# Six fixed blocks of expert work without tables, and own terms added behind a block's last group, in a graph network with a mixture of experts

## What was changed

Six blocks (three of expert 0, three of expert 1) become fixed: they hold rows of the first 16 tiles only, their places in the row table are constants, their weights are loaded ahead of the other six experts' and used from where they land, without a copy. The row table's first three blocks of these two experts are filled with empty rows at the start, and after the first four blocks the next free place of the two experts is moved behind them. TensorE takes the first product of the first of them ahead of the last tile's transpose, gate and placing, and the rest right behind. The tables count the remaining blocks. SyncE's queue issues the eight fills that two queues shared. The six blocks' PSUM banks and buffers move. In the graph layers, VectorE sets the diagonal by one operation, the count it holds having been taken once in the first layer, so that the adjacency group waits for the diagonal alone; the own terms are made apart and their products run behind the last group of each block.

```diff
...
+HEXP = 2
+HEAD = HEXP * UB
+HT = 4
...
-    BLOCKS = -(-(2 * N + E * (P - 1)) // (P * UB)) * UB
+    BLOCKS = -(-(2 * N + HEAD * P + E * (P - 1)) // (P * UB)) * UB
...
+        def where(m, c):
+            if isinstance(m, int) and m * UB + c < HEAD:
+                return m * UB + c, head_in[m * UB + c], 16
+            return c % UB, block_in[c % UB], m * 16 + (c // UB - 1) * 16
+        def expert_of(engine, m, c):
+            if isinstance(m, int) and m * UB + c < HEAD:
+                return (m * UB + c) // UB
+            return engine.value_load(block_expert_i[0:1, ds(m * UB + c, 1)], min_val=0, max_val=E - 1)
...
+            for e in range(HEXP):
+                sp.dma_start(rows_d[e * RB * P:(e * RB + UB) * P, :].rearrange("(b p) r -> p b r", p=P),
+                             fill[:, :].rearrange("p (b r) -> p b r", b=1).to_broadcast([P, UB, RW])).then_inc(fill_put, 16)
...
+            def load_weights(es):
+                sp.dma_start(we1[:, es, :, :].rearrange("p e k n -> p (e k) n"),
+                             W1[es, :, :].rearrange("e (k p) n -> p (e k) n", p=P)).then_inc(expert1_in, 16)
+                sp.dma_start(we2[:, es, :, :].rearrange("p e k n -> p (e k) n"),
+                             W2[es, :, :].rearrange("e (k p) n -> p (e k) n", p=P)).then_inc(expert2_in, 16)
+            def load_block(m, c):
+                u, landed, _ = where(m, c)
+                if isinstance(m, int):
+                    pos = (c // UB) * RB + c % UB
+                    sp.dma_start(xb[:, u, :], rows_d[pos * P:pos * P + P, :]).then_inc(landed, 16)
+                    return
+                pos = sp.value_load(block_pos_i[0:1, ds(m * UB + c, 1)], min_val=0, max_val=E * RB)
+                sp.wait_ge(bx_turned, m * UB + (c + 1 - UB))
+                sp.wait_ge(dest_made, m * UB + (c + 1 - UB))
+                sp.dma_start(xb[:, u, :], rows_d.rearrange("(b p) r -> b p r", p=P)[ds(pos, 1), :, :]
+                             .rearrange("b p r -> (b p) r")).then_inc(landed, 16)
+            sp.wait_ge(ring_used, group_of(1, BLKS - 1, 2))
+            load_weights(slice(0, HEXP))
             put_residual(BLKS - 2)
-            sp.wait_ge(ring_used, group_of(1, BLKS - 1, 2))
-            sp.dma_start(we1[:, :, :, :].rearrange("p e k n -> p (e k) n"),
-                         W1.rearrange("e (k p) n -> p (e k) n", p=P)).then_inc(expert1_in, 16)
             sp.wait_ge(ring_used, group_of(1, BLKS - 1, 4))
...
-            sp.dma_start(we2[:, :, :, :].rearrange("p e k n -> p (e k) n"),
-                         W2.rearrange("e (k p) n -> p (e k) n", p=P)).then_inc(expert2_in, 16)
             sp.dma_start(b2_all[:, :, :].rearrange("p e d -> p (e d)"),
                          b2.rearrange("e d -> (e d)").rearrange("(a n) -> a n", a=1).to_broadcast([P, E * D])).then_inc(bias2_in, 16)
+            sp.wait_ge(ring_used, group_of(1, BLKS - 1, QG))
+            for k in range(2):
+                sp.wait_ge(scattered[k], 16 * 2 * sum(len(tiles_of(b)) for b in range(k, HT, 2)))
+            for c in range(HEAD):
+                load_block(0, c)
+            load_weights(slice(HEXP, E))
             put_residual(BLKS - 1)
-
-            def load_block(m, c):
-                u = c % UB
-                pos = sp.value_load(block_pos_i[0:1, ds(m * UB + c, 1)], min_val=0, max_val=E * RB)
-                if c >= UB:
-                    sp.wait_ge(bx_turned, m * UB + (c + 1 - UB))
-                    sp.wait_ge(dest_made, m * UB + (c + 1 - UB))
-                sp.dma_start(xb[:, u, :], rows_d.rearrange("(b p) r -> b p r", p=P)[ds(pos, 1), :, :]
-                             .rearrange("b p r -> (b p) r")).then_inc(block_in[u], 16)
-
-            fill_ends(sp, range(0, E // 2))
+            fill_ends(sp, range(E))
             middle = middle_turns(sp)
             for k in range(2):
                 sp.wait_ge(scattered[k], 16 * 2 * sum(len(tiles_of(b)) for b in range(k, BLKS, 2)))
-            sp.wait_ge(fill_put, 16 * (E + 1))
-            for u in range(UB):
-                load_block(0, u)
-            with sp.Fori(0, middle + 1) as m:
+            sp.wait_ge(fill_put, 16 * (E + 1 + HEXP))
+            with sp.Fori(1, middle + 1) as m:
...
+            last_residual()
             take_x(0, 0)
+            root(BLKS - 1)
+            take_turned(BLKS - 1)
             take_x(0, 1)
             gelu(0, 0)
-            for c in range(UB):
+            for c in range(2 * UB - 1):
                 take_x(0, c + 2)
                 gelu(0, c + 1)
-            with act.Fori(0, middle) as m:
+            middle = middle_turns(act)
+            take_x(0, 2 * UB + 1)
+            gelu(0, 2 * UB)
+            with act.Fori(1, middle) as m:
...
-                at_end = (L, b) == (0, 0)
-                if at_end:
-                    pe.wait_ge(first_diag, BW)
-                elif diag_of(b, q):
-                    pe.wait_ge(own_made, own_upto[L, b, q])
-
-                def own_rest(j, last):
-                    for f in range(F):
-                        mm = pe.matmul(bank[base + f][:, j * P:j * P + P], own_of(L, b)[:, j, f * P:f * P + P], ident_r[:, :],
-                                       start=False, stop=last)
-                    return mm
-
+                if diag_of(b, q):
+                    pe.wait_ge(diag_made, own_upto[L, b, q])
                 for s in range(q * SG, q * SG + SG):
-                    mine = s in tiles_of(b) and not at_end
                     for k in range(2):
                         for f in range(F):
-                            last = s == TILES - 1 and k == 1 and not mine and not at_end
                             to, of = bank[base + f], pieces[:, s, k, f * P:f * P + P]
                             moving = (ring_of(g)[:, :, s % SG, :] if w == BW * P else ring_of(g)[:, 0, s % SG, 0:P])
-                            mm = pe.matmul(to[:, 0:w], of, moving, start=(s == 0 and k == 0), stop=last)
-                    if mine:
-                        mm = own_rest(s - b * BW, s == TILES - 1)
-                if at_end and q == QG - 1:
-                    pe.wait_ge(own_made, BW)
-                    for j in range(BW):
-                        mm = own_rest(j, j == BW - 1)
+                            mm = pe.matmul(to[:, 0:w], of, moving, start=(s == 0 and k == 0), stop=False)
+                if q == QG - 1:
+                    pe.wait_ge(own_made, own_upto[L, b, q])
+                    for j in range(len(tiles_of(b))):
+                        for f in range(F):
+                            mm = pe.matmul(bank[base + f][:, j * P:j * P + P], own_of(L, b)[:, j, f * P:f * P + P], ident_r[:, :],
+                                           start=False, stop=j == len(tiles_of(b)) - 1)
                 mm.then_inc(ring_used, 1)
...
-            turn_rows(b + 1)
-            gate(b + 1)
-            place(b + 1)
...
             def first_product(m, c):
                 u = c % UB
                 pe.wait_ge(bx_out, m * UB + (c + 1))
-                pe.wait_ge(w_copied, m * UB + (c + 1))
+                fixed = isinstance(m, int) and c < HEAD
+                if not fixed:
+                    pe.wait_ge(w_copied, m * UB + (c + 1))
                 if c >= UB:
                     pe.wait_ge(bg_out, m * (UB * KH) + (c + 1 - UB) * KH)
                 for q in range(KH):
                     for k in range(KD):
-                        mm = pe.matmul(bank[u][:, q * P:q * P + P], w_now[u][:, k, q * P:q * P + P], xbT[:, k, :],
+                        of = we1[:, c // UB, k, q * P:q * P + P] if fixed else w_now[u][:, k, q * P:q * P + P]
...
-            middle = middle_turns(pe)
-            pe.wait_ge(expert2_in, 16)
+            pe.wait_ge(expert1_in, 16)
             turn_x(0, 0)
             first_product(0, 0)
             turn_x(0, 1)
-            for c in range(UB):
+            turn_rows(BLKS - 1)
+            gate(BLKS - 1)
+            place(BLKS - 1)
+            pe.wait_ge(expert2_in, 16)
+            pe.wait_ge(slots_made, BLKS)
+            for c in range(2 * UB - 1):
                 step(0, c)
-            with pe.Fori(0, middle) as m:
+            middle = middle_turns(pe)
+            pe.wait_ge(expert2_in, 32)
+            step(0, 2 * UB - 1)
+            with pe.Fori(1, middle) as m:
...
-            def own_term(L, b, j, t):
-
-                pieces, to = (xp, gp)[L], own_of(L, b)[:, j, :]
-                small = own_lo[L][:, :]
-                then(v.tensor_scalar(small, pieces[:, t, 1, :].bitcast(F32), lo_c[:, t:t + 1], None, ALU.mult))
-                v.scalar_tensor_tensor(out=to, in0=pieces[:, t, 0, :].bitcast(F32), scalar=lo_c[:, t:t + 1], in1=small,
-                                       op0=ALU.mult, op1=ALU.add).then_inc(own_made, 1)
+            def own_terms(L, b):
+                for j, t in enumerate(tiles_of(b)):
+                    if L == 1 and staged_slot(t) is not None:
+                        v.wait_ge(gp_in[t // SG], 16)
```

(154 more changed lines are left out.)

12 lines of the change are left out of this document (4 added, 8 removed).

## The program it belongs to

```python
def _gin_agg(h, src, dst, eps, n_nodes):
    agg = jax.ops.segment_sum(h[src], dst, num_segments=n_nodes)
    return (1.0 + eps) * h + agg
h = _gin_agg(x, src, dst, eps1, n); h = relu(h @ W1a + b1a); h = relu(h @ W1b + b1b)
h = _gin_agg(h, src, dst, eps2, n); h = relu(h @ W2a + b2a); out = h @ W2b + b2b
...
_, idx = jax.lax.top_k(x @ Wg + bg, K)          # K = 2 of E = 8
mask = jax.nn.one_hot(idx, E).sum(axis=-2)
h = gelu(einsum('td,edh->teh', xf, W1) + b1[None]); y = einsum('teh,ehd->ted', h, W2) + b2[None]
out = einsum('ted,te->td', y, mf)
```

## Where the time went without the edit

| | before |
|---|---|
| median of three runs | 1227.05 us (1226.75 to 1228.31) |
| the profiled execution | 1227.51 us, span 1225.5 us |
| TensorE busy | 1083.9 us (88% of the span) |
| VectorE, ScalarE, GpSimd busy | 501.7, 343.4, 187.1 us |
| mean granted TensorE clock | 0.964 |

### Profiler output for the unedited kernel

How to read it: one execution, slowest core, us unless ns; L and a number is a source line. 1 busy time by engine, 2 the same in 40 slices (tenths; PEclk the granted TensorE clock), 3 DMA queues, 4 the chain that set the end, 5 groups by cost and what they waited for, 6 DMA issues and landing times.

```text
span 1225.5 us, 17208 instructions
## 1 busy us (share of the span) xinstructions
PE 1083.9 (88%) x5071; PEld 795.9 (65%) x5072; DVE 501.7 (41%) x1252; ACT 343.4 (28%) x641; POOL 187.1 (15%) x170
## 2 busy tenths in 40 slices
PE   4666666699999999999798999999999919999996
PEld 1323333475656556565577888888888719999995
DVE  7999999720302020200305242322414443333331
ACT  2888788711111110211010000000000104344432
POOL 1004300000000000000004020202021133444443
PEclk9998999899999999999899999999999959999998
DMA  8257554762423233322664353434343683444442
GB/s 227 118 210 300 215 215 196 255 226 90 163 89 130 86 129 137 129 102 65 228 256 179 110 178 124 164 103 163 128 139 107 217 251 55 69 67 69 69 69 28
DMA packets 82568, 179.31 MB, mean 146 GB/s; under 512 B 13170, under 2 KB 52027, under 8 KB 82261
## 3 DMA queue, kind: packets, MB, share of 16 engines
q1 hardware_dynamic: 69350, 159.46, 37.5%
q0 software_dynamic: 12144, 18.61, 7.5%
q10 hardware_dynamic: 1023, 0.53, 0.2%
HBM read 114.63 MB, written 64.61 MB: 146 GB/s over the span
## 4 chain that ended last, share of the span: by engine, by line
PE 71%; DMA 10%; DVE 9%; issue 5%; ACT 3%; SPq 0%; DVEq 0%; POOL 0%; POOLq 0%; ACTq 0%
PE psum L783 33%; PE psum L805 7%; DMA out_dram<-yb,dest_i 7%; PE psum L815 6%; PE psum L950 5%; PE psum L754 4%; PE psum L961 4%; PE psum L855 4%; PE psum L797 4%; DVE pick_m L1075 3%; DMA ring<-a_d 2%; DVE pick_s L1075 2%; ACT strip L609 2%; ACT psum L591 1%; PE psum L772 1%
## 5 line engine op out<-in xcount | busy, mean ns | idle before, releaser
L783 PE MATMUL psum<-ring,gp 128*128 128x512 f32 x1200 | 287.4, 396 | 10.4 <-ACT aT L627 6.9
L783 PEld LDWEIGHTS psum<-ring,gp 128*128 128x128 f32 x1200 | 225.0, 190 | 56.5 <-ACT aT L627 7.0
L754 PE MATMUL psum<-pick_m,pick_s 128*128 128x400 f16 x616 | 130.0, 357 | 72.2 <-DVE pick_m L1075 28.0
L783 PE MATMUL psum<-ring,xp 128*128 128x512 f32 (+1 forms) x680 | 160.6, 388 | 0.0
L754 PEld LDWEIGHTS psum<-pick_m,pick_s 128*128 128x128 f16 x616 | 62.8, 102 | 139.2 <-issue 116.2
L1075 DVE TENSOR_TENSOR pick_m<-key,col_h 128x2800 f16<-128x2800 f16 x88 | 142.9, 1624 | 0.0
L783 PEld LDWEIGHTS psum<-ring,xp 128*128 128x128 f32 x680 | 119.6, 189 | 32.0 <-issue 11.6
L950 PEld LDWEIGHTS psum<-xbT,w_now 128*128 128x128 f32 x864 | 107.1, 195 | 4.9 <-ACT xbT L691 2.2
L950 PE MATMUL psum<-xbT,w_now 128*128 128x128 f32 x864 | 107.8, 279 | 1.4 <-DVE w_now L1315 0.9
L545 POOL DMA_INDIRECT out_dram<-yb,dest_i x54 | 84.8, 1570 | 138.4 <-DMA out_dram<-yb,dest_i 103.7
L961 PE MATMUL psum<-we,hbT 128*128 x432 | 102.0, 379 | 0.0
(11 more groups left out here) (197 smaller groups left out, 887.7 us busy)
## 6 DMA issues: line engine op xcount, KB each, us to landing
ring<-a_d SPq DMA_DIRECT2D x59, 1280.0 KB, 5.8
a_d<-strip SPq DMA_DIRECT2D x55, 640.0 KB, 3.0
we<-in_L_ffn_W_dram SPq DMA_DIRECT2D x2, 4096.0 KB, 21.1
xb<-rows_d SPq DMA_DIRECT2D x54, 128.5 KB, 2.1
g_d<-g_st POOLq DMA_DIRECT2D x11, 512.0 KB, 2.9
a_d<-strip SPq DMA_DIRECT2D x1, 3200.0 KB, 11.0
ring<-a_d SPq DMA_DIRECT2D x10, 320.0 KB, 3.4
xp_f<-in_x_dram SPq DMA_DIRECT2D x1, 3072.0 KB
```

The costliest lines, as they stand in the source:

```text
L754: pe.matmul(psum[:, ds(off, MC)], pick_s[h][:, k, :], pick_m[h][:, k, :], start=False, stop=False, skip_group_check=True).then_inc(items_d ...
L783: mm = pe.matmul(to[:, 0:w], of, moving, start=(s == 0 and k == 0), stop=last)
```

## On the chip

The kernel now needs 2.8% less time.

| | before | after |
|---|---|---|
| median | 1227.68 us (1226.75 to 1230.32, 4 runs) | 1193.74 us (1193.04 to 1195.36, 4 runs) |
| ratio to before, with its 95% interval | | 0.9724 (0.9713 to 0.9736) |
| span of the profiled execution | 1225.5 us | 1192.2 us |
| TensorE busy | 1083.9 us | 1078.4 us |
| mean granted TensorE clock | 0.964 | 0.972 |

The change makes the kernel 33.9 us shorter. The forecast was 1207 us, about 20 us shorter: the way is right, the size is not.

The account below looks back on a forecast made before the run. TensorE was taken to set the pace from the first layer's sums to the end; 16 + 4 - 1 + 3 = 22 us gave 1205 us, stated as 1207 us for small losses. No range was given; the strongest slower case was about 1248 us.

Parts of the forecast that it names:

- filling the hole ahead of the experts: Between the last tile's placing and the first expert block: six blocks needing no tables fill TensorE's 18.2 us wait; 16 us come out.
- the own terms of the graph layers: Graph layers: TensorE's two waits for an own term, 3.5 and 1.1 us, mostly go, as VectorE has spare time: 3 us.
- 2 us of their sum were kept back for losses: Head loads queueing behind weights lose a little: 1207 us said instead of 1205 us.
- 2 us for the last slots: In the hole ahead of the experts: the blocks' steps still wait for the last tile's slots, so about 2 us stay.
- what runs ahead under the wait for the last tile's norm: Ahead of the experts: the first block's transposes and cold first product run under that wait, worth 4 us.
- fills that come late: Fill issued later, from one queue: expected hidden by six blocks from about 992 to 1015 us; 1 us off for the rest.
- The case for slower: Second layer: own terms made at one place, 5 to 6 us exposed at each of six blocks, plus padding: about 1248 us.
- a further turn of three blocks: Experts, within the slower case: padding makes one more turn of three blocks needed, 11 us.

## Review

### Why the prediction was wrong: the own terms were worth 15.5 us, not 3

The kernel went from 1227.68 to 1193.74 us, 33.9 us less; 1207 us were forecast. The forecast had two terms: 19 us from filling the hole ahead of the experts, in which TensorE waited 18.2 us for the first block's rows, and 3 us from the own terms of the graph layers; 2 us of their sum were kept back for losses. The first term came out slightly smaller, at 16 to 18 us. The second was mis-sized by a factor of five, and that is the miss.

**Main cause of the surplus: VectorE's work at the border of the two layers.** With the change to the own terms alone, and the experts as before, the kernel took 1211.88 us: 15.5 us less than before. The forecast had looked for TensorE's waits that name an own term (3.5 and 1.1 us), and had taken most of these. The largest wait that the own terms caused names another engine: 6.9 us for aT, ScalarE's copy of a block's sums. The timeline of the kernel before, at the border (start us, us, engine, line, operation; in brackets the idle time ahead and its releaser):

```profile
581.17 0.35 DVE L1136 SCALAR_TENSOR_TENSOR diag_f<-ident,scale,ring 128x128 f32<-128x128 f32 x1 [16.07 <-DMA ring<-a_d]
...
590.80 0.75 DVE L1122 SCALAR_TENSOR_TENSOR own<-gp,lo_c,own_lo 128x512 fp32r<-128x512 f32 x1
...
591.47 1.28 DVE L1148 TENSOR_TENSOR g_st<-psum,g_st 128x512 fp32r<-128x512 f32 x2
...
595.46 0.59 ACT L643 CAST g_st<-psum 128x512 fp32r<-128x512 f32 x1 [12.37 <-DMA g_d<-g_st]
...
599.89 0.59 ACT L643 CAST g_st<-psum 128x512 fp32r<-128x512 f32 x1 [3.85 <-DMA g_d<-g_st]
600.37 0.44 ACT L627 COPY aT<-psum 128x128 f32<-128x128 f32 x2
...
600.87 3.78 PE L783 MATMUL psum<-ring,gp 128*128 128x512 f32 x8 [6.90 <-ACT aT L627]
```

It reads as a relay. From 581.17 to 591.47 us VectorE makes the diagonals and the own terms of the next layer's first four tiles, one after the other. Behind them in its order stand the rests of four tiles of g (the first layer's output, kept as a rounded part and its rest); ScalarE had rounded the first of them by 579.65. They pass through two staging buffers, so ScalarE's rounding of the third tile waits for a store of the first, which waits for VectorE's rest: ScalarE stands still for 12.4 us, then for 3.9. The copy of the last block's sums, for which TensorE waits ahead of the second layer's first group, stands behind the rounding in ScalarE's order, and TensorE waits 6.9 us. After the change the same place reads:

```profile
579.51 1.14 DVE L1190 SCALAR_TENSOR_TENSOR ring<-ident,own_up,ring 128x128 fp32r<-128x128 f32 x4 [15.97 <-DMA ring<-a_d]
580.57 1.28 DVE L1198 TENSOR_TENSOR g_st<-psum,g_st 128x512 fp32r<-128x512 f32 x2
```

Four diagonals take 1.1 us instead of 10.3 us with their own terms, the rests follow at once, and TensorE's wait for aT is 0.5 us. That this order is the cause, and not the place of the own products on TensorE, was shown by putting 9 us of VectorE work on scratch back at that place in the changed kernel: the wait for aT came back with 6.0 us and the time rose by 10.8 us, to 1204.52 (7.6 us of it stand in the trace, from the first layer's last full block to the second's). A second delay, at VectorE's first diagonal of the second layer's second block, brought back a wait of 3.4 us; both delays together cost 13.5 us (1207.20 us; 12.9 us in the same stretch of the trace), nearly all of the 15.5. The 2 us that are left were not isolated; the 1.1 us wait of the last block would be among them.

**The step that failed: "two waits for an own term ... should mostly go: 3 us".** It counted the waits by the engine and the tile that they name, and the 6.9 us wait that names ScalarE's aT, in the same view of waits, stood in no term. And it counted a wait by its length alone, without the clock. The stretches behind the two waits before, and the same adjacency groups after, without the own products (16 and 4 of the matmuls before), which now run behind a block's last group (columns: window, its length, busy us and number of instructions of TensorE, its weight loads, VectorE, ScalarE, GpSimd, the granted clock, the DMA share, GB/s):

```profile
600.90:614.20 13.30, 13.30 (x57) 11.11 (x58) 0.30 (x1) 0.00 (x0) 0.53 (x1) 0.82 0.74 285
614.20:629.30 15.10, 14.64 (x90) 12.87 (x88) 0.00 (x0) 2.95 (x8) 0.00 (x0) 1.00 0.70 281
663.70:674.90 11.20, 11.20 (x45) 9.21 (x46) 7.18 (x18) 0.00 (x0) 0.00 (x0) 0.85 0.13 54
```

```profile
592.50:601.70 9.20, 9.20 (x41) 7.61 (x42) 0.00 (x0) 0.00 (x0) 0.00 (x0) 1.00 1.01 379
...
649.30:658.40 9.10, 9.10 (x42) 7.52 (x41) 0.48 (x2) 2.42 (x4) 0.00 (x0) 1.00 0.43 146
```

TensorE was busy all through the first and the third window before, and the granted clock was 0.82 and 0.85: part of each ran at 1.2 GHz behind the wait, until the clock rose to 2.4 GHz. After the change both stretches have a clock of 1.00. A clock of 0.82 over 13.3 us costs 2.4 us against the full clock, one of 0.85 over 11.2 us costs 1.7 us. With them, 6.4 us of the wait for aT, the 3.5 and the 1.1 us make 15.1 us, close to the measured 15.5, and to the 15.2 us by which the traces shorten the stretch from the first layer's last full block to the second's.

**The hole: right in its mechanism, slightly too large.** The forecast let six blocks into the hole and expected 19 us: the 18.2 us wait less 2 us for the last slots, 4 us for what runs ahead under the wait for the last tile's norm, 1 us off for fills that come late. The fixed blocks took 18.1 us by two runs (1211.88 us without them, 1193.74 with them), and by the traces of before and after 16.1 us. The parts show in TensorE's waits: 18.2 us became 0.9, 2.4 us are left ahead of the second fixed block's first product, and the wait for the last tile's norm fell from 3.7 to 0.3 us. The 2 us kept back for the fixed blocks' loads, which might have queued behind weights, were not needed: no wait of TensorE for such a load shows. That the late fills stay hidden was right by a narrow margin. TensorE waits 0.9 us for the first block by the tables. With the last residual put ahead of the weights, so that the weights came some 5 us later, this wait was 6.8 us and the kernel took 1201.95 us. At the end 2.3 us are given back: the last addition to the output is issued 5.9 us after the last bias began (1177.59 to 1183.47 us), where it had been 3.6 us (1214.12 to 1217.72). 2.0 of the 2.3 us lie in the last step alone: from the last addition but one to the last it is 5.32 us, where it had been 3.34. Writing the last residual ahead of the weights did not mend that, and its cause was not found.

**The case for slower did not come.** It feared that VectorE's own terms, made at one place, would be exposed on TensorE in each block of the second layer. (The first of the two operations of an own term took 0.49 us, less than the 0.76 us that were assumed.) After the change no wait for an own term shows; they are needed only behind a block's last group. Nor did padding bring a further turn of three blocks: 54 blocks were loaded before and after. And 3.9 us of VectorE work that were added where VectorE waits for a load left the time at 1193.81 us.

### What to carry to other kernels

Ask of every wait of the pacing engine, whichever engine it names, what held that engine up, and go on until an engine is found that was working on something not yet needed; here 10 us of VectorE work for the next layer stood in its order ahead of 1.3 us that the present one waited for. Take what only a later step needs out of the way of such an engine's nearer work, and let the consumer wait for the small part alone. Price a wait of TensorE of a few us with the clock behind it: here 6.9 and 3.5 us of waiting cost 2.4 and 1.7 us more.

### What the runs showed of the hardware

- An operation of VectorE that otherwise takes 0.35 us took 8.04 to 8.06 us in the kernels before and after, beside a GpSimd addition that was under way:

```profile
634.56 14.02 POOL L563 TENSOR_TENSOR xs<-xs,b2b_all 128x6400 f32<-128x6400 f32 x1 [13.74 <-DMA xs<-in_x_dram]
```

```profile
640.69 8.04 DVE L1190 SCALAR_TENSOR_TENSOR ring<-ident,own_up,ring 128x128 fp32r<-128x128 f32 x1 [13.79 <-DMA ring<-a_d]
```

  GpSimd's ends at 648.58 us and VectorE's at 648.73: it stood until the other was done. The Trainium skill, "SBUF — State Buffer", section "SBUF: two separate sides", says that VectorE, in an operation with two SBUF inputs, and a GpSimd operation that reads SBUF share a port pair by an exclusive lock that whoever starts first holds for the whole instruction. This trace agrees, with 8.04 against 0.35 us. Before the change the second block's own term stood behind this operation, and from there the 3.5 us wait of TensorE came; with the diagonal alone behind it, TensorE does not wait.
- Behind a wait of 3.4 us, made in the changed kernel by holding VectorE up, the granted clock was 0.79 from 654.9 to 666.3 us, and the group there took 11.58 us instead of 9.33. The level is 1.2 GHz for a part of it, then 2.4 GHz.
- Large transfers issued just before held up the issuing engine: SyncE's issue of the last residual, 53 rows of 1 KB, took 11.07 us behind 6 MB of weights (first row, the changed kernel), and 0.26 us ahead of them (second row, the residual put first).

```profile
964.78 11.07 SPq L436 DMA_DIRECT2D out_dram<-xs  x1
```

```profile
963.90 0.26 SPq L436 DMA_DIRECT2D out_dram<-xs  x1
```
